# First thresholds of layer 1's selection from query and key norms, and the down projection dequantised by VectorE in layer 0's attention

### What does this kernel compute?

```python
xn = layernorm(x)
x = x + attention_0(xn) + lora_experts_0(xn)      # causal softmax; rotary embedding
xn = layernorm(x)
x = x + attention_1(xn) + ffn_1(xn)

def attention_1(xn):
    q, k, v = rope(xn @ Wq.T), rope(xn @ Wk.T), xn @ Wv.T     # 32, 8, 8 heads of 16
    draft = einsum('bhqd,bhkd->bhqk', q, k) + causal          # masked: lowest float
    keep = top_k(draft, 128).indices                          # in each row
    scores = draft / sqrt(16), masked outside keep
    return softmax(scores) @ v @ Wo.T

def ffn_1(xn):
    Wg, Wu, Wd = (NF4_CODE[q] * absmax for each of three matrices)   # 1792x512, 1792x512, 512x1792
    return (silu(xn @ Wg.T) * (xn @ Wu.T)) @ Wd.T
```

### What was edited?

- Layer 1's projection squares the rotated queries and keys (bf16, transposed), sums each query's squares by head with a small matmul (`by_head`), and keeps each key feature's sum over a tile. At the start of layer 1's attention the key sums are added up over tiles, multiplied with the query sums, and one square root and two tables give all first probes and their ends (`guess`). ScalarE's `square` passes over the scores go, and GpSimd copies a wave's guess instead of computing it.
- The down projection is dequantised by VectorE in layer 0's attention: in each of the first 14 units a block of 128x512, in 21 passes that each follow one of the first 21 maxima. Loads and stores of it move to the SyncE queue. GpSimd's pieces in layer 1's attention go.
- `TARGET`, the count that the probes aim at, goes from 124.5 to 124.6.

```diff
@@ -84,7 +84,8 @@
 RING = 4
 GROUP_BUFFERS = 4
 POOL_JOINS = 6
-TARGET = TOP - 3.5
+DOWN_STEPS = 21
+TARGET = TOP - 3.4
 FROZEN = 7.5
...
                 for c in range(RB):
                     mm = nc.tensor.transpose(TR_PS[:, c, :], b["r", k][:, c * P:(c + 1) * P], identf[:, :])
                 mm.then_inc(sem(f"r_transposed_{l}"), 1)
+                if l == 1:
+                    pe.wait_ge(sem("squared_1"), CREDIT + i + 1)
+                    pe.wait_ge(sem("norms_kept_1"), CREDIT + i)
+                    for c in range(RB - 1):
+                        mm = nc.tensor.matmul(NORM_PS[:, c * 8:c * 8 + 8], b["sq", k][:, c, :], by_head[:, :], start=True, stop=True)
+                    mm.then_inc(sem("norms_done_1"), 1)
                 if l == 0:
                     pe.wait_ge(sem("zm_ready_0"), CREDIT + i + 1)
                     nc.tensor.transpose(ZT_PS, b["zm", k][:, :], identf[:, :]).then_inc(sem("z_transposed_0"), 1)
...
                 act.wait_ge(sem(f"r_transposed_{l}"), CREDIT + i + 1)
                 act.wait_ge(sem(f"stored{k}_{l}"), ONE_DMA + slot_stores(l, i, k))
                 nc.scalar.activation(b["parts", k][:, 0], TR_PS, ACT.Copy).then_inc(sem(f"part1_ready_{l}"), 1)
+                if l == 1:
+                    act.wait_ge(sem("part1_ready_1"), CREDIT + i + 1)
+                    act.wait_ge(sem("norms_done_1"), CREDIT + i - 1)
+                    nc.scalar.activation(b["sq", k][:, 0:RB - 1], b["parts", k][:, 0, 0:RB - 1], ACT.Square)
+                    nc.scalar.activation(b["sq", k][:, RB - 1], b["parts", k][:, 0, RB - 1], ACT.Square,
+                                         accum_out=key_norms[:, seq, bass.ds(pos, 1)]).then_inc(sem("squared_1"), 1)
+                    act.wait_ge(sem("norms_done_1"), CREDIT + i + 1)
+                    nc.scalar.activation(norms[:, seq, :, bass.ds(pos, 1)].rearrange("p h a -> p (h a)"), NORM_PS,
+                                         ACT.Copy).then_inc(sem("norms_kept_1"), 1)
                 if l == 0:
                     act.wait_ge(sem("z_transposed_0"), CREDIT + i + 1)
                     nc.scalar.activation(b["zT", k][:, :], ZT_PS, ACT.Copy).then_inc(sem("zT_ready_0"), 1)
...
             v.wait_ge(sem(f"weights_in_{l}"), 16 * N_WEIGHTS[l])
             if l == 0:
                 dve.tensor_copy(identb[:, :], identf[:, :])
+                dve.tensor_reduce(by_head_f[:, :], identf[:, :].rearrange("p (h d) -> p h d", d=HD), AX.X, ALU.add)
+                v.drain()
+                dve.tensor_copy(by_head[:, :], by_head_f[:, :])
                 dve.tensor_copy(causalb[:, :], causalf[:, :])
 
...
@@ -734,25 +754,19 @@
 
             credit(pe, 1, "s_done", "st_done", "av_done", "rows_done", "max_in_psum")
             pe.wait_ge(sem("att_consts_1"), 1)
+            nc.tensor.matmul(PAIR_OT, b["ones"][:, :], b["by_tile"][:, :, :, :].rearrange("p g s j -> p (g s j)"),
+                             start=True, stop=True).then_inc(sem("key_sums_1"), 1)
             for w in range(2):
                 for n in range(NTILE):
                     stored_scores(n, w, w, w * NTILE)
             over_turns(pe, turn)
 
         def pair_scalar(act, b):
-            def square(n, w, k, first):
-
-                j, r = divmod(n, 2)
-                m = n - 2
-                act.wait_ge(sem("s_used_1"), CREDIT + first + (n + 1))
-                act.wait_ge(sem("squared_1"), CREDIT + w * NTEST + (m - 1))
-                x = SCOL[j]
-                nc.scalar.activation(b["squares", m % 2][:, 0:j * P], b["S", k % 2][:, r, x:x + j * P], ACT.Square,
-                                     accum_out=b["ssq", k % 2][:, r, j:j + 1]).then_inc(sem("squared_1"), 1)
-
-            def sign(m, w, k):
+            def sign(m, w, k, first):
 
                 rnd, (r, j) = m // NTEST, TESTED[m % NTEST]
+                if rnd == 0:
+                    act.wait_ge(sem("s_used_1"), CREDIT + first + 2 * j + r + 1)
                 if j == 1:
                     if rnd < 3:
                         act.wait_ge(sem("t_ready_1"), CREDIT + w * 6 + rnd * 2 + (r + 1))
@@ -795,24 +809,19 @@
                             copy_max(TURN_AT.index(s - 3), w, k)
                     if following:
                         for m in range(2 * s, 2 * s + 2):
-                            sign(m, w + 1, nxt)
+                            sign(m, w + 1, nxt, NTILE if isinstance(w, int) and w == 0 else store_tile(w - 1))
                 for j in range(1, NB):
-                    if ahead:
-                        for r in range(2):
-                            square(2 * j + r, w + 2, k, store_tile(w))
                     if following:
-                        sign(3 * NTEST + j - 1, w + 1, nxt)
+                        sign(3 * NTEST + j - 1, w + 1, nxt, None)
                 if before:
                     copy_out(3, w - 1)
 
-            credit(act, 1, "p_ready", "max_turned", "ot_copied", "signed", "squared")
+            credit(act, 1, "p_ready", "max_turned", "ot_copied", "signed")
             act.wait_ge(sem("att_consts_1"), 1)
-            for n in range(2, NTILE):
-                square(n, 0, 0, 0)
+            act.wait_ge(sem("sums_ready_1"), 1)
+            nc.scalar.activation(norms[:, :, :, :], norms[:, :, :, :], ACT.Sqrt, scale=1.0 / HD).then_inc(sem("roots_ready_1"), 1)
             for m in range(SIGNS):
-                sign(m, 0, 0)
-            for n in range(2, NTILE):
-                square(n, 1, 1, NTILE)
+                sign(m, 0, 0, 0)
             over_turns(act, turn)
 
         def bracket(eng, e, b, tmp, k, rs):
...
@@ -848,37 +857,10 @@
             tt(probe[:, :, 0, :], probe[:, :, 0, :], gap[:, :, 0, :], ALU.subtract)
             eng.drain()
...
-                               res).then_inc(sem("dw_moved"), 16)
-
-        def pair_gpsimd(pool, b, dw):
+        def pair_gpsimd(pool, b):
 
             g = nc.gpsimd
             credit(pool, 1, "t_ready", "t4_ready")
-            g.memset(b["half"][:, :, :], 0.5)
             g.memset(b["minus"][:, :, :], -1.0)
             for j in range(1, NB):
                 g.memset(b["excess"][:, :, j:j + 1], float(width(j) - 2 * TARGET))
@@ -886,26 +868,30 @@
             pool.wait_ge(sem("att_consts_1"), 1)
             pool.wait_ge(sem("tables_in"), 32)
             g.tensor_scalar(b["kappa"][:, :], b["kappa"][:, :], FAR, 1.0, ALU.mult, ALU.mult)
+            g.tensor_scalar(b["table", 0][:, :], b["quant"][:, :], 1.0, 1.0, ALU.mult, ALU.mult)
             pool.drain()
-
-            def wave(w, k, c):
+            for n, op in ((1, ALU.subtract), (2, ALU.add)):
+                g.tensor_tensor(b["table", n][:, :], b["quant"][:, :], b["kappa"][:, :], op)
+            pool.drain()
...
+            pool.wait_ge(sem("roots_ready_1"), 1)
+            for n in range(3):
+                g.tensor_tensor(b["guess", n][:, :, :, :].rearrange("p w r j -> p (w r) j"), norms[:, :, :, :].rearrange("p s h j -> p (s h) j"),
+                                b["table", n][:, :].rearrange("p (a j) -> p a j", a=1).to_broadcast([P, 2 * WAVES, NB]), ALU.mult)
+            pool.drain()
+
+            def wave(w, k):
+                pool.wait_ge(sem("mask_ready_1"), CREDIT + (w - 2) * NTILE + 1)
+                stand_alone(pool)
+                probe, ends = b["probe", k], b["ends", k]
+
+                def guess(n):
+                    return b["guess", n][:, bass.ds(w, 1), :, :].rearrange("p a r j -> p (a r) j")
+                g.tensor_copy(probe[:, :, 0, :], guess(0))
+                for end in range(2):
+                    g.tensor_copy(ends[:, :, end, 0, :], guess(1 + end))
+                    g.memset(ends[:, :, end, 1, :], (2 - 4 * end) * FAR)
+                pool.drain()
                 for r in range(2):
-                    rs = slice(r, r + 1)
-                    pool.wait_ge(sem("squared_1"), CREDIT + w * NTEST + (NTEST - 1 + r))
-                    stand_alone(pool)
-                    u1 = b["pmove"][:, rs, 0, 0, 1:NB]
-                    far = b["pmove"][:, rs, 0, 1, 1:NB]
-                    probe, ends = b["probe", k][:, rs, :, 1:NB], b["ends", k][:, rs, :, :, 1:NB]
-                    g.tensor_tensor(u1, b["ssq", k][:, rs, 1:NB], b["half"][:, rs, 1:NB], ALU.pow)
-                    for end in range(2):
-                        g.memset(ends[:, :, end, 1, :], (2 - 4 * end) * FAR)
-                    pool.drain()
-                    for dst, tab in ((probe[:, :, 0, :], "quant"), (far, "kappa")):
-                        g.tensor_tensor(dst, u1, b[tab][:, 1:NB].rearrange("p (a n) -> p a n", a=1), ALU.mult)
-                    pool.drain()
-                    for end, op in enumerate((ALU.subtract, ALU.add)):
-                        g.tensor_tensor(ends[:, :, end, 0, :], probe[:, :, 0, :], far, op)
-                    pool.drain()
                     pool.sem_inc(sem("t_ready_1"), 1)
                 for rnd in range(3):
                     for r in range(2):
@@ -919,18 +905,10 @@
```

(144 more changed lines are left out.)

### What did one profiled run look like?

How to read it: one execution, slowest core, us unless ns; L and a number is a source line. 1 busy time by engine, 2 the same in 40 slices (tenths; PEclk the granted TensorE clock), 3 DMA queues, 4 the chain that set the end, 5 groups by cost and what they waited for, 6 DMA issues and landing times.

```text
span 4579.3 us, 79769 instructions
## 1 busy us (share of the span) xinstructions
PE 3419.8 (75%) x19988; PEld 1490.5 (33%) x20176; DVE 2668.8 (58%) x6837; ACT 2388.2 (52%) x5488; POOL 2638.9 (58%) x5492
## 2 busy tenths in 40 slices
PE   6869898999652566666666666656676777899998
PEld 3433333333331222222222222323232333344443
DVE  4656666662554777677777777777777885000001
ACT  0104444443117778787877787878787883000000
POOL 7777777777826767676767676767667441000000
PEclk8879998999776667676767676767676776999999
DMA  2234323212230000000000101010101000300003
GB/s 81 67 74 63 51 54 57 49 40 69 75 84 17 18 18 21 19 20 20 18 23 14 26 14 26 14 26 15 26 14 24 11 12 4 124 1 9 0 0 82
DMA packets 298101, 158.22 MB, mean 35 GB/s; under 512 B 236208, under 2 KB 257712, under 8 KB 297552
## 3 DMA queue, kind: packets, MB, share of 16 engines
q1 hardware_dynamic: 285904, 119.24, 12.2%
q0 software_dynamic: 11648, 33.05, 2.5%
HBM read 105.79 MB, written 45.61 MB: 33 GB/s over the span
## 4 chain that ended last, share of the span: by engine, by line
POOLq 29%; PE 18%; issue 17%; POOL 8%; DVE 2%; DMA 1%; DVEq 1%; SPq 0%; ACT 0%; ACTq 0%
PE banks L1607 8%; POOLq L415 7%; POOLq L845 6%; POOLq L411 5%; PE banks L1615 4%; PE banks L259 2%; PE banks L1543 2%; POOL pmove L828 2%; POOLq L829 1%; POOLq L902 1%; POOL pgap L838 1%; POOLq L835 1%; POOL pflag L825 1%; POOLq L837 1%; POOLq L847 1%
## 5 line engine op out<-in xcount | busy, mean ns | idle before, releaser
L763 ACT ACTIVATE junk<-S,probe 128x256 bf16<-128x256 f32 (+6 forms) x1568 | 1279.0, 820 | 318.6 <-POOLq L908 255.7
L633 PE MATMUL banks<-K,Q 128*128 128x512 bf16 (+3 forms) x1377 | 527.0, 426 | 418.0 <-DVE S L943 220.4
L700 PE MATMUL banks<-PT,V 128*32 128x128 f32 x4608 | 334.2, 338 | 299.2 <-ACT PT L772 269.6
L1371 ACT ACTIVATE gPT<-banks 128x1024 f32<-128x1024 f32 x320 | 299.4, 936 | 312.6 <-PE banks L1289 194.7
L772 ACT ACTIVATE PT<-banks 128x512 f32<-128x512 f32 (+1 forms) x640 | 347.8, 544 | 144.2 <-PE banks L684 135.0
L982 DVE TENSOR_SCALAR_CACHE_REDUCE y<-S,probe 128x256 bf16<-128x256 f32 (+6 forms) x448 | 393.6, 879 | 47.3 <-issue 0.2
L943 DVE TENSOR_SCALAR_CACHE_REDUCE S<-banks 128x640 f32<-128x640 f32 (+7 forms) x512 | 379.9, 749 | 57.5 <-PE banks L636 56.0
L990 DVE MAX8 top<-banks 128x8 f32<-128x256 f32 (+6 forms) x448 | 371.5, 829 | 44.7 <-PE banks L639 25.3
L1607 PE MATMUL banks<-ffn_x,w_gu 128*128 128x512 f32 x896 | 386.7, 594 | 12.6 <-DMA w_gu<-gate_up_weights 12.6
L1414 DVE TENSOR_REDUCE gmax<-banks 128x1 f32<-128x512 f32 (+3 forms) x432 | 279.7, 668 | 158.0 <-PE banks L1260 92.6
L633 PEld LDWEIGHTS banks<-K,Q 128*128 128x128 bf16 x1472 | 142.2, 110 | 648.9 <-DVE S L943 365.1
(11 more groups left out here) (217 smaller groups left out, 6775.0 us busy)
## 6 DMA issues: line engine op xcount, KB each, us to landing
gQ<-qkT SPq DMA_DIRECT2D x128, 128.0 KB, 4.2
Q<-qkT SPq DMA_DIRECT2D x256, 64.0 KB, 2.1
qkT<-parts SPq DMA_DIRECT2D x96, 160.0 KB, 2.4
o<-attended SPq DMA_DIRECT2D x32, 256.0 KB, 3.4
K<-qkT SPq DMA_DIRECT2D x256, 32.0 KB, 2.0
gate_up_weights<-dq_res POOLq DMA_DIRECT2D x32, 224.0 KB, 2.4
w_gu<-gate_up_weights SPq DMA_DIRECT2D x14, 512.0 KB, 8.9
xin<-in_x SPq DMA_DIRECT2D x16, 256.0 KB, 2.8
```

Source lines behind the costliest of these rows:

```text
L633: mm = nc.tensor.matmul(ps[:, lo:hi], b["Q", k][:, r, j * P:(j + 1) * P], b["K", k][:, lo:hi], start=True, stop=not (diagonal or lacking i ...
L700: mm = nc.tensor.matmul(PAIR_OT[32 * g:32 * g + 32, :], b["V", k % 2][:, c, :], b["PT", slot(s)][:, r, at:at + P], start=(c == 0), stop=(c ...
L763: nc.scalar.activation(b["junk", (m + k) % 2][:, 0:width(j)], b["S", k % 2][:, r, x:x + width(j)], ACT.Sign, bias=b["probe", k % 2][:, r, ...
L1371: nc.scalar.activation(b["PT", slot(s)][:, :, 0:wide], score_banks(s).rearrange("p a (h q) -> p (a h) q", h=2)[:, :, 0:wide], ACT.Exp).the ...
```

### What were the times without the change?

| | us |
|---|---|
| median of 3 runs | 4588.36 (4582.69 to 4590.51) |
| the profiled execution | 4580.85 (span of its records 4579.3) |

### What was predicted before the run?

GpSimd's serial chain was taken to set the pace in layer 1's attention; 410 us saved less 140 and 25 us paid back gave 245 us, so 4340 us, range 4210 to 4460.

### What happened to the run time?

Slower: a run takes 0.59% more time than it did.

The changed kernel takes 4608.36 us in the median (4598.33 to 4625.52, 10 runs) against 4582.06 us (4576.58 to 4590.51, 10 runs): ratio 1.0059, 95% interval 1.0044 to 1.0074. It is 0.6% slower. The exact selection was taken in no wave.

A forecast was written before the change was run, and what follows sets the result against it.

The forecast's parts named there:

- both large terms: 410 us saved in layer 1's attention waves, and 140 us paid back in layer 0's attention.
- the second cause of the gain: Layer 1's attention: first thresholds from a table remove the wait for ScalarE's sums of squares at every wave's opening.
- Waves: 410 us forecast: Layer 1's attention: 62 us a wave, saving 28 x 13.9 + 4 x 5.3 = 410 us.
- Layer 0's attention: 140 us forecast: VectorE's 21 passes in each of 14 units cost 10 us a unit after partial hiding, 140 us.
- the price of a pass: Layer 0's attention: a VectorE pass of 128x512 takes 692 ns, up to 14.5 us a unit.
- Projection: 25 us forecast: Layer 1's projection: two squares, a small product and a copy for each of 16 tiles add about 25 us.
- The other side: Layer 1's attention: rows miss the window, exact selection costs some 370 us a wave, two waves about 5080 us; slower 0.11.

The follow-up runs named there:

- the norms alone: Changed kernel with the down projection dequantised on GpSimd in layer 1's attention as before, without layer 0's passes; only first thresholds from norms stay: 4580.1 us, ratio 1.0001.

### Why was the prediction wrong?

I had forecast 4340 us, 245 us faster; it came out 26 us slower. That GpSimd's dequantisation held the waves back and that VectorE would pay for it in layer 0's attention was right; both large terms were mis-sized, and the norms, named as the second cause of the gain, brought none.

**Waves: 410 us forecast, 252 measured.** The step that failed was reading a floor from a busy share. I took VectorE's 55 us of busy time in a wave and added a guess to reach 62. A wave takes 66.6 us with VectorE busy for 55, and it is nearly full all the same: of the other 11.6 us some 2.5 go at the branch behind the exact selection's test, about 3 are waits for TensorE, and the rest are short gaps, 0.5 us at the most in the two waves looked at, such as those at its drains. The waves that carried no dequantisation had shown the same share, 82%, at 67.3 us, so that pace was the floor to take: 28 x (75.9 - 67.3) = 241 us, close to the 252 measured. That VectorE sets this pace two runs show. Running the test for the exact selection twice, 3.4 us more of VectorE alone, made a wave 3.1 us longer (4706.9 us); leaving test and branch out, 7.1 us less, made it 3.4 us shorter (4491.2 us), after which VectorE waits longer for TensorE's scores (9.0 instead of 2.9 us in two waves).

**Which half bought the waves.** I credited the norms with removing a wait at the opening of each wave. With the norms alone, and the dequantisation still on GpSimd, the kernel took 4580.1 us (ratio 1.0001): a wave still needed 74.6 us where it had needed 75.9, since GpSimd waits for the first seven counts whether it computes the guess or copies it. With the move alone the waves took 66.4 us, with both 66.6. The gain in the waves came from the move.

**Layer 0's attention: 140 us forecast, 257 measured.** The step that failed was the price of a pass. I took 692 ns from an addition that reads PSUM, so 14.5 us a unit, of which 4.5 were to hide and 10 to stay. The passes, reading and writing SBUF while GpSimd dequantised the gate and up weights there, took 1.0 us in the mean, 21.1 us a unit. Some 16.6 us of that stayed and 4.5 hid, so the hidden part was sized right, and the 6.6 us by which the passes are longer came on top in each of 14 units: 92 us. With GpSimd's dequantisation cut to three passes a block, in one execution, they took 0.43 and 0.69 us, 13.2 us a unit, and the stage grew by 125 us instead of 251. A second term had been put at nothing: VectorE's first pass waited 17.7 us for its block to arrive. With the 7 us that lie ahead of the stage, 140 + 92 + 18 + 7 is the 257 measured. That the wait lengthens the stage in full is argued, from the first unit's end 33.5 us later, and was not tried by itself.

On the Trainium skill, "GPSIMD Engine Reference", section "Specifications": the page says that GpSimd shares its SBUF interfaces with VectorE and contends with instructions of VectorE that have two SBUF inputs or run in a two-port mode. The traces agree for the passes with two inputs, and give the size: 0.69 us became 1.0 to 1.2 in the mean. The passes with one input were slowed too, from 0.43 us to between 0.47 and 1.03; whether those run in a two-port mode no run shows.

**Projection: 25 us forecast, 23 measured,** by cancelling. The norms cost 33 to 37 us there, and with the move alone the stage took 14 us less than before (162.8 against 176.4 us), probably because GpSimd's gate and up dequantisation, which had reached into it until 1293 us, was over when it began; that cause was not tried by itself.

**The other side.** I had put the danger in rows that the norms' guess would miss; no wave took the exact selection.

The main cause: the move of the down projection takes 263 us out of layer 1's waves (first to last count) and ends layer 0's attention 269 us later, so that with a projection 14 us shorter it is worth 0.3% alone (4568.7 us, ratio 0.9971). The norms then add 37 us to the projection and take nothing off the waves, which makes the whole 0.6% slower (1.0059). From the move alone to both the medians differ by 40 us and the profiled executions by 26; the profiled ones lie 10 us under the one median and 4 over the other. What the small step of `TARGET`, which came with the norms, does by itself was not tried.

### What carries over to other kernels?

Take the floor of a stage from a stretch that already runs without the cost to be removed, not from an engine's busy share: VectorE, with many short instructions a wave, was full here at 82%. Work moved between engines has to be priced with what the other engines do at its new place, in the same memory, and its first load has to be issued before it is wanted. A value made ready early helps only if its consumer isn't kept by something else at the same point; try each half of a two-part change alone.

### What did the runs show of the hardware?

VectorE's passes of 128x512 in fp32 with two SBUF inputs took 693 ns with GpSimd idle and up to 1629 ns beside it; those with one input 427 ns and up to 1.39 us. On the Trainium skill, "VectorE: DVE Perf Modes", section "The TRN2 errata": its formula for an fp32 `tensor_tensor` addition gives 691 ns for 512 elements. The undisturbed `tensor_tensor` pass, a product, agrees with 692 ns, and `scalar_tensor_tensor`, which the formula does not name, took 693. GpSimd's own gate and up work ended later as well: its last block was stored at 1332.7 us instead of 1293.8. With the norms alone, where VectorE has no passes there, that was at 1312.0 us, so contention explains a part of it at most.

TensorE's granted clock was lower where TensorE waited more for VectorE. In one unit of the changed kernel the first ten passes start between 510 and 525 us, the last eleven between 526 and 549. The stretch of the last eleven was granted 0.68 of the full rate, the stretches before and after it 0.93 and 0.94: a mix of the levels 1.2 and 2.4 GHz in the one, nearly all 2.4 GHz in the others. TensorE waited for VectorE's maxima for 7.3 of the 32 us in it, and for 3.8 and 2.6 of the 26 us beside it (columns as in the stretches above):

```profile
500.00:526.00 26.00, 21.79 (x179) 8.34 (x177) 19.72 (x33) 10.65 (x15) 20.52 (x25) 0.93 0.68 122
526.00:558.00 32.00, 25.00 (x142) 7.85 (x142) 27.14 (x41) 8.32 (x10) 25.69 (x31) 0.68 0.07 22
558.00:584.00 26.00, 22.64 (x191) 8.82 (x189) 19.64 (x32) 11.00 (x14) 22.18 (x26) 0.94 0.43 57
```

Over the whole stage it fell to 0.80, from 0.94 in the kernel before:

```profile
319.00:1076.00 757.00, 691.49 (x5562) 270.85 (x5622) 473.09 (x880) 336.81 (x417) 581.44 (x737) 0.94 0.29 51
```

What part of the 125 us that stay with GpSimd idle is this clock was not tried.
